# Expert rows added by accumulating indirect stores to a DRAM copy of the residual, instead of gathered and added on VectorE

**Profiler page.** The page is one execution under the profiler, slowest core; times in us unless marked ns, Lnnn a source line. Parts: engine busy times, 40 slices in busy tenths (PEclk is TensorE's granted clock), DMA queues, the critical chain, the costliest instruction groups (busy, mean ns, idle before and its releaser), DMA issues.

```text
span 831.3 us, 12185 instructions
## 1 busy us (share of the span) xinstructions
PE 717.1 (86%) x4454; PEld 353.2 (42%) x4454; DVE 601.5 (72%) x1377; ACT 435.9 (52%) x827; POOL 151.7 (18%) x204
## 2 busy tenths in 40 slices
PE   5639989999999999999999999599799999832990
PEld 3512322233334333343333333345567777721780
DVE  6639889988888999888996753648795676750333
ACT  2501446576776666666667777233355556301530
POOL 5700000100003111010110112201130003254442
PEclk9855699999999999999999999889899999955995
DMA  5669600000430002500000000500000000002105
GB/s 129 151 120 135 161 1 1 1 2 1 59 57 2 2 1 40 76 1 1 2 2 0 2 1 1 227 1 1 1 1 1 1 2 27 11 16 66 32 27 165
DMA packets 30223, 31.66 MB, mean 38 GB/s; under 512 B 3892, under 2 KB 26492, under 8 KB 29892
## 3 DMA queue, kind: packets, MB, share of 16 engines
q1 hardware_dynamic: 28372, 28.35, 15.9%
q0 software_dynamic: 1792, 2.54, 1.0%
HBM read 20.64 MB, written 11.12 MB: 38 GB/s over the span
## 4 chain that ended last, share of the span: by engine, by line
PE 69%; DVE 19%; DMA 4%; issue 3%; ACT 2%; SPq 2%; POOL 1%; POOLq 0%; DVEq 0%; ACTq 0%
PE ps L1235 66%; DVE tmax L904 8%; SPq L373 2%; DMA QS<-qk_parts_dram 2%; DVE stats L801 1%; DVE KS L1058 1%; POOL slot_in_dram L595 1%; DVE nrm L815 1%; DVE QS L922 1%; PE ps L1326 1%; DMA KS<-picked_dram 1%; ACT pT L672 1%; DVE mv L806 1%; PE ps L1595 1%; DVE pT L1006 0%
## 5 line engine op out<-in xcount | busy, mean ns | idle before, releaser
L904 DVE TENSOR_REDUCE tmax<-ps 128x1 f32<-128x512 f32 (+3 forms) x640 | 349.1, 603 | 69.7 <-PE ps L1235 67.3
L672 ACT ACTIVATE pT<-ps 128x512 f32<-128x512 f32 (+3 forms) x640 | 298.5, 537 | 187.0 <-PE ps L1235 184.6
L1235 PE MATMUL ps<-KS,QS 96*128 96x512 bf16 (+3 forms) x640 | 228.3, 370 | 27.6 <-DMA QS<-qk_parts_dram 18.2
L1235 PE MATMUL ps<-QS,KS 104*128 104x512 bf16 (+3 forms) x640 | 221.8, 354 | 3.3 <-ACT pT L672 1.6
L1235 PE MATMUL ps<-pT,Vg 128*32 128x512 f32 (+3 forms) x1280 | 151.3, 545 | 0.4 <-ACT pT L672 0.2
L1235 PEld LDWEIGHTS ps<-KS,QS 96*128 96x128 bf16 x640 | 63.5, 99 | 178.8 <-DVE tmax L904 132.2
L573 POOL TENSOR_SCALAR_AFFINE_SELECT pT<-pT 128x512 f32<-128x512 f32 x64 | 40.8, 637 | 418.5 <-ACT pT L672 418.5
L1235 PEld LDWEIGHTS ps<-QS,KS 104*128 104x128 bf16 x640 | 62.6, 99 | 72.1 <-ACT pT L672 32.0
L1235 PE MATMUL ps<-hT,pfold 128*128 128x512 f32 x128 | 60.1, 592 | 0.0
L743 ACT ACTIVATE KS<-ps 128x1024 f32<-128x1024 f32 x32 | 32.8, 1024 | 51.3 <-PE ps L1235 51.3
L1235 PE MATMUL ps<-causal,identb 128*128 128x128 bf16 x256 | 59.7, 234 | 0.0
(11 more groups left out here) (200 smaller groups left out, 671.8 us busy)
## 6 DMA issues: line engine op xcount, KB each, us to landing
QS<-in_L_ffn_w_dram SPq DMA_DIRECT2D x2, 2048.0 KB, 10.1
KS<-qk_parts_dram SPq DMA_DIRECT2D x9, 384.0 KB
qk_parts_dram<-shared SPq DMA_DIRECT2D x24, 128.0 KB, 2.5
picked_dram<-zeros SPq DMA_DIRECT2D x1, 2048.0 KB, 22.3
KS<-picked_dram SPq DMA_DIRECT2D x8, 256.0 KB, 4.7
QS<-qk_parts_dram SPq DMA_DIRECT2D x6, 256.0 KB
slot_in_dram<-zeros SPq DMA_DIRECT2D x1, 1320.0 KB, 17.1
QS<-qk_parts_dram SPq DMA_DIRECT2D x3, 384.0 KB
```

Source lines behind the costliest of these rows:

```text
L672: act.activation(pT[:, u % 3, j, off:CW], ps[:, n % 3, off:CW], ACT.Exp, scale=SCALE)\
L904: dve.tensor_reduce(tmax[:, it % 2, HG * qi + j, kc:kc + 1], ps[:, 3 + a % 3, 0:w], AX.X, ALU.max).then_inc(a_maxed, 1)
L1235: return pe.matmul(o, lhsT, rhs, start=start, stop=stop, skip_group_check=True)
```

**Starting point.**

| | before |
|---|---|
| median of 3 runs | 832.29 us (830.98 to 832.81) |
| span of the profiled execution | 831.3 us |
| TensorE busy | 717.1 us (86%) |
| VectorE busy | 601.5 us (72%) |
| GpSimd busy | 151.7 us (18%) |
| DMA moved over the span | 31.66 MB |
| DMA share and rate, 770 to 811 us | 0.09, 26 GB/s |
| DMA share and rate, 818 to 832 us | 0.81, 225 GB/s |

**Reference program.**

```python
gates = jax.nn.softmax(logits, axis=-1)
_, topk_idx = jax.lax.top_k(gates, TOP_K)
...
h = jax.nn.gelu(jnp.einsum('ecd,edh->ech', buf, w1) + b1[:, None, :], approximate=False)
out = jnp.einsum('ech,ehd->ecd', h, w2) + b2[:, None, :]
gathered = out[e_idx, pos_g]
weights = (gates * valid).astype(x.dtype)
y = jnp.einsum('ned,ne->nd', gathered, weights)
...
x = x + gb * y      # the residual X, 2048 x 128, plus the experts' weighted rows
```

**Modification.**

`picked` is replaced by `summed`, a DRAM buffer of 2048 token rows and 128 spare rows. Only the spare rows are filled with zeros. X is stored to `summed` chunk by chunk once the second layer's attention has been added to it. The 24 indirect stores now accumulate (`compute_op=ALU.add`), with one row number per token whatever the choice; empty slots go to the spare rows, one for each partition, where before their row lay out of bounds and was dropped. Two experts can hold the same token, so the stores of an expert wait until all stores of the expert before have landed. At the end one DMA copies the 2048 rows from `summed` to the output, DRAM to DRAM; the loads of `picked`, the eight additions on VectorE and the four stores of X to the output are gone. The row numbers take eight small VectorE instructions in place of ten, and GpSimd makes a column of spare row numbers earlier.

```diff
-        picked = nc.dram_tensor("picked_dram", (2 * S, D), F32, kind="Internal").ap()
+        summed = nc.dram_tensor("summed_dram", (S + P, D), F32, kind="Internal").ap()
...
-            for dst in (slot_in, picked):
+            for dst in (slot_in, summed[S:S + P, :]):
                 n = dst.shape[0] // P
                 load(dst.rearrange("(t p) d -> p t d", p=P),
                      zeros[:, 0:dst.shape[1]].unsqueeze(1).to_broadcast([P, n, dst.shape[1]]), zero_filled)
...
             load(eb2b, eb2.rearrange("(a e) d -> a e d", a=1).to_broadcast([P, E, D]), ex_loaded)
+            for t in range(CH):
+                sp.wait_ge(y1_read, t + 1)
+                load(summed[CW * t:CW * t + CW, :].rearrange("(t p) d -> p t d", p=P),
+                     X[:, CT * t:CT * t + CT, :], x_summed)
             sp.wait_ge(scattered, 16 * 2 * TILES)
...
-            for t in range(CH):
-                for k in range(2):
-                    load(gath[:, k, CT * t:CT * t + CT, :],
-                         picked[S * k + CW * t:S * k + CW * t + CW, :].rearrange("(t p) d -> p t d", p=P),
-                         picked_loaded[t])
-            for t in range(CH):
-                sp.wait_ge(out_ready, t + 1)
-                load(out[0].rearrange("(t p) d -> p t d", p=P)[:, CT * t:CT * t + CT, :],
-                     X[:, CT * t:CT * t + CT, :], out_stored)
-            sp.wait_ge(out_stored, 16 * CH)
+            load(out[0].rearrange("(p t) d -> p (t d)", p=P), summed[0:S, :].rearrange("(p t) d -> p (t d)", p=P),
+                 out_stored)
+            sp.wait_ge(out_stored, 16)
...
             pool.wait_ge(meta_ready, 1)
+            pool.wait_ge(x_summed, 16 * CH)
             for e in range(E):
+                if e >= 1:
+
+                    pool.wait_ge(eo_sent[(e - 1) % 2], 16 * ET * ((e - 1) // 2 + 1))
                 for n in range(ET):
                     pool.wait_ge(eo_ready, ET * e + n + 1)
                     m = min(P, CAP - P * n)
                     pool.indirect_dma_start(
-                        picked[:, :], bass.IndirectOffsetOnAxis(ap=to_row[0:m, e, n:n + 1], axis=0),
-                        eo[0:m, e % 2, n, :], None, bounds_check=2 * S - 1, oob_is_err=False)\
+                        summed[:, :], bass.IndirectOffsetOnAxis(ap=to_row[0:m, e, n:n + 1], axis=0),
+                        eo[0:m, e % 2, n, :], None, compute_op=ALU.add)\
                         .then_inc(eo_sent[e % 2], 16)
...
-            for t in range(CH):
-                dve.wait_ge(picked_loaded[t], 16 * 2)
-                at = slice(CT * t, CT * t + CT)
-                xc = X[:, at, :]
-                gc = gath[:, 0, at, :]
-                link(dve.tensor_tensor(gc, gc, gath[:, 1, at, :], ALU.add))
-                dve.tensor_tensor(xc, xc, gc, ALU.add).then_inc(out_ready, 1)
```

More of the change, by code:

```diff
@@ L100, in adaln_two_layers @@
         neghalf = sb("neghalf", [P, CT])
+        spare_int = sb("spare_int", [P, 1], I32)
+        spare_row = sb("spare_row", [P, 1])
         onerow = hT[0:2, 1, 1:1 + S // 2].bitcast(BF16)
@@ L287, in adaln_two_layers @@
         eo_sent = [sem(f"eo_sent{i}") for i in range(2)]
-        picked_loaded = [sem(f"picked_loaded{i}") for i in range(CH)]
-        out_ready = sem("out_ready")
+        x_summed = sem("x_summed")
         out_stored = sem("out_stored")
@@ L305, in adaln_two_layers @@
             "p (e t d) -> p e t d", e=E, t=ET)
-        gath = KSf[:, 0:2 * TILES * D].rearrange("p (k t d) -> p k t d", k=2, t=TILES)
         xsT = vgf[:, 0:SLOTS]
@@ L548, in later_constants @@
                     link(pool.memset(blockmask[BLK * j:BLK * j + BLK, BLK * j:BLK * j + BLK], 1.0))
+                link(pool.iota(spare_int[:, :], pattern=[[0, 1]], base=S + 1, channel_multiplier=1))
+                link(pool.tensor_copy(spare_row[:, :], spare_int[:, :]))
                 link(pool.memset(upto[:, :], 1.0))
@@ L1201, in _ @@
             link(dve.tensor_tensor(smeta[:, 2, :, :], smeta[:, 2, :, :], smeta[:, 3, :, :], ALU.add))
[L1202 to L1207, removed]
+            link(dve.tensor_scalar(smeta[:, 4, :, :], number, 0.0, spare_row[:, 0:1], ALU.is_equal, ALU.mult))
+            link(dve.tensor_tensor(smeta[:, 5, :, :], number, smeta[:, 4, :, :], ALU.add))
+            dve.tensor_scalar(to_row[:, :, :], smeta[:, 5, :, :], -1.0, None, ALU.add).then_inc(meta_ready, 1)
             weight = smeta[:, 2, :, :]
```

**Outcome.** Slower: a run takes 0.53% more time than it did.

The changed kernel took 835.63 us (834.6 to 836.48, 6 runs) against 832.08 us before on the same chip (829.94 to 833.75, 6 runs): a ratio of 1.0053, interval 1.0039 to 1.0066. (The two medians alone divide to 1.0043, inside that interval.) By the medians it is about 3.5 us slower.

What follows compares the result with a forecast made beforehand. TensorE's pace of 5.74 us was taken to bound the experts. The last store landing at 821.2 us (costing 3.8) plus 6.4 after it (saving 7.5) gave a span of 827.6, median 828.5 us, range 824.0 to 838.0.

Steps and rivals of the forecast that it cites:

- the slower case: Accumulating stores landing at 4.0 us make GpSimd's cycle 6.8 us, replacing TensorE's; about 836.5 us; chance of slower 0.23.
- the issue of a store: GpSimd's three stores per expert: 2.56 us from first to last issue, taken from the plain stores' rows.
- the cycle: GpSimd's time per expert: 2.56 us issues, 3.0 landing, 0.2 semaphore, 5.8 us in all beside TensorE's 5.74.
- The landing: An accumulating store of expert rows takes 3.0 us to land, a plain one 2.14, as it also reads its target.
- The tail: After the last store lands: one 1 MB copy, 6 us plus 0.4 to issue, 6.4 for 13.9, saving 7.5 us.
- Off the path: Zero fill, stores of X and row numbers were said to lie off the path.

**Why the prediction was wrong.**

**The main cause.** The change trades a shorter tail for a longer row of stores, and the row lost more: against a second trace of the kernel before, 13.5 us more from the first store of expert rows to the last landing, and 8.5 us less behind it. An accumulating indirect store of 128 rows costs GpSimd 1.55 us to issue where a plain one costs 0.97, and lands about 3.0 us after its issue began where a plain one takes 2.14. With three stores per expert and a wait for the landing of the expert before, GpSimd's cycle became 3.71 + 3.02 + 0.27 = 7.00 us (three issues, landing, next issue), over TensorE's 5.74, and set the pace of seven cycles. With the addition taken out of the stores and the wait kept, the kernel took 824.63 us; with the wait taken out and the addition kept (odd experts into a second buffer, their rows left out of the output), 826.25; with both taken out, 821.96; with both, about 835.6. Neither alone makes it slower than the kernel before at 831.08 us; the two together do.

**Direction: wrong.** 828.5 us was forecast, faster with a chance of 0.69. The kernel was 3.5 us slower (ratio 1.0053, interval 1.0039 to 1.0066). The time of 835.63 us lay inside the range of 824 to 838, whose upper end came from the slower case.

**The step that failed: the issue of a store, and with it the cycle.** The prediction took 2.56 us from the first to the last issue of three, from plain stores, as if the addition changed only the landing, and got a cycle of 5.8 us beside TensorE's 5.74, so that the middle experts would hardly slip. The issues measured 3.71 us and the cycle 7.0. Seven cycles took 821.32 - 772.46 = 48.9 us, where 40.6 were forecast: 8.3 us. The last expert's own three issues added 1.2 us more. The rest is small: 0.2 us for the last landing, -0.6 for the tail, and -2.6 because the experts began at 772.46 us and not at 775.07. Together that is 6.5 us, and the span was 834.0 where 827.6 was forecast. The earlier start was mostly luck that helped the forecast: 2.2 us of it also stand in the second trace of the kernel before.

The traces show a count that goes with the slower issue: 368 packets for an expert's three accumulating stores and 96 for three plain ones, with the same rows. That GpSimd's extra time is spent on writing those packets is inferred, not shown. The Trainium skill, "DMA: Bandwidth & Descriptors", section "Anatomy of one DMA — SWDGE (gpsimd) path", lists the time to generate descriptors as small and variable. If GpSimd's extra time is that work, the measurement differs: 0.58 us more per store of 128 rows, paid in every cycle.

**The landing: the number right, the reason mostly not.** 3.0 us were taken for an accumulating store without a row to show it, because it must also read its target, and 2.95 to 3.13 us were measured in the chain of waits, 3.2 for the last. But a landing is counted from the start of the issue. From an expert's third issue to the next expert's first took 3.29 us, and 2.39 us in the kernel with plain stores and the same wait; of these 0.90 us the longer issue (1.43 us in place of 0.90) makes 0.53, which leaves at most about 0.4 us for reading the target. That the estimate fitted was in part luck.

**The tail: right in kind, a little too long.** One copy of 1 MB from DRAM to DRAM in place of 2 MB of loads, additions and stores was forecast to leave 6.4 us; it left 5.8, from 13.9 (14.25 in the second trace of the kernel before).

**Off the path: right.** The 2 MB zero fill was said to cost nothing. With it put back, the changed kernel took 835.64 us. The stores of X and the row numbers were said to cost nothing either; the changed kernel's experts began their stores at 772.46 us, and those of the kernel before, in its second trace, at 772.85.

**The slower case: the mechanism was named, the quantity was not.** The prediction said that above TensorE's pace every microsecond is paid eight times, and put 836.5 us on a cycle of 6.8 us. The cycle came to 7.0 and the time to 835.6; that the two times lie so close is helped by the earlier start and the shorter tail. But it let the cycle grow only by a landing of 4.0 us. The landing measured 3.0, and the issues did the rest: the cycle is 2.09 us longer than the 4.91 that plain stores with the same wait showed, 1.19 from the first two issues, 0.53 from the third and 0.37 behind it.

**The wait cannot just go.** The Trainium skill, "DMA: Bandwidth & Descriptors", section "Rules for kernel authors", says that an accumulating DMA reads its target and writes it later, that a write landing in between is lost, and that one must wait for the earlier DMA's semaphore. No run here tests that; it is why the run without the wait used two buffers. A version that adds the second buffer at the end was not tried.

**What to carry to other kernels.**

Before moving an addition into an indirect store, price the whole cycle of the issuing engine (issues, landing, and the wait that keeps two additions to a row apart) and compare it with the pace of the engine that feeds it. While the cycle stays under that pace, only the last round pays; once over it, every round does, and two costs that were each small (2.7 and 4.3 us here) came to 13.7 together. A term taken from the plain form of an instruction deserves its own branch in the sum, above all if it is multiplied.

**What the runs showed of the hardware.**

- An accumulating indirect store of 128 rows of 512 bytes took GpSimd 1.55 us, and one of 64 rows 1.43 us; the plain ones took 0.97 and 0.91.
- The 24 accumulating stores showed as 2944 packets on the software DMA queue and the 24 plain ones to the same rows as 768, with 1.31 MB in both. From 770 us to the end these packets took 23.8% of the 16 DMA engines' time over 64.0 us, and 5.4% over 52.8 us.
- One copy of 1 MB from DRAM to DRAM, issued by SyncE as 128 rows of 8 KB, landed 5.3 us after its issue.
- TensorE's granted clock went from 0.50 (1.2 GHz) to 1.00 (2.4 GHz) at about 92 us in one execution of the kernel before and at about 97 us in another, with TensorE busy in all windows ahead of both. The stretch around it, from about 77 to 157 us, was 1.5 us longer where the clock rose at 97, nearly half of the outcome measured here. With only one trace of each kernel it would have been put down to the removed fill.
